# A vision tower's expert stage: the tiles shared by two experts as three passes, with GpSimd weighing and splitting them

### Which function is being tuned?

```python
expert_weights = jnp.einsum('bk,bke->be', topk_vals, pw[topk_idx])
h = jax.nn.gelu(jnp.einsum('bsd,edf->ebsf', x, W1) + b1[:, None, None, :], approximate=False)
out_e = jnp.einsum('ebsf,efd->ebsd', h, W2) + b2[:, None, None, :]
return jnp.einsum('be,ebsd->bsd', expert_weights, out_e)
```

### Which lines change?

The down product of a mixed tile becomes the same three passes as any other. GpSimd weighs a mixed tile twice from g: once into g_mix in float32, once into g_hi rounded to fp32r. VectorE subtracts the second from the first for g_lo. GpSimd also takes over the low part of z (`split_z`) for the next pair. VectorE's `weigh` is gone.

```diff
@@ -283,6 +283,7 @@
         w_hi_done, w_lo_done = sem("w_hi_done"), sem("w_lo_done")
         row_summed, second_gate, unit_weights_done = sem("row_summed"), sem("second_gate"), sem("unit_weights_done")
         zp_hi_done, zp_ready = sem("zp_hi_done"), sem("zp_ready")
+        pool_hi = sem("pool_hi")
         up_ready, gelu_done, act_hi, dve_hi, g_ready, down_done = \
             sem("up_ready"), sem("gelu_done"), sem("act_hi"), sem("dve_hi"), sem("g_ready"), sem("down_done")
         late_hi, late_lo = sem("late_hi"), sem("late_lo")
@@ -350,6 +351,7 @@
 
         ACT_HI = [s for s in range(HT) if not mixed(s) and s not in (3, 5)]
         DVE_HI = [3, 5]
+        POOL_HI = [s for s in range(HT) if mixed(s)]
 
         def hi_before(s, which):
 
@@ -548,15 +550,44 @@
             for k in range(2):
                 pool.wait_ge(h1_saved[k], 32 * ((DUOS + 1 - k) // 2))
 
+            def split_z(j):
+
+                b = j.k % 2
+                src = z2T[:, bass.ds(j.count(2, 0), 2), :].rearrange("p b t -> p (b t)")
+                pool.wait_ge(zp_hi_done, j.count(1, 1))
+                pool.tensor_tensor(zp_lo[:, b, :], src, zp_hi[:, b, :].bitcast(F32), ALU.subtract).then_inc(zp_ready, 1)
+
             def mlp(halves):
-                adds = adds_of(halves)
+                tiles, adds = halves * HT, adds_of(halves)
                 used = SLOTS + 1 if halves == 1 else WEIGHTS
+
+                def weigh(j, s):
+                    k = ring(j, s, halves, 4)
+                    pool.wait_ge(gelu_done, j.count(tiles, s + 1))
+                    pool.wait_ge(ewp_ready, j.count(1, 1))
+                    if not (j.first() and s < HT):
+                        pool.wait_ge(g_ready, j.count(tiles, s - HT + 1))
+                    pool.tensor_tensor(g_mix[:, s % 2, :].rearrange("p (b t) -> p b t", b=2),
+                                       g[:, k, :].rearrange("p (b t) -> p b t", b=2),
+                                       ewp[:, j.k % 2, slot_of(s), :].unsqueeze(2).to_broadcast([P, 2, PLACES]),
+                                       ALU.mult).then_inc(pool_hi, 1)
+                    if not (j.first() and s < 4):
+                        pool.wait_ge(down_done, j.count(tiles, s - 3))
+                    pool.tensor_tensor(g_hi[:, k, :].rearrange("p (b t) -> p b t", b=2),
+                                       g[:, k, :].rearrange("p (b t) -> p b t", b=2),
+                                       ewp[:, j.k % 2, slot_of(s), :].unsqueeze(2).to_broadcast([P, 2, PLACES]),
+                                       ALU.mult).then_inc(pool_hi, 1)
 
                 def pair(j):
 
                     if j.number() not in (0, 1):
                         pool.wait_ge(y_added, j.count(adds, -adds))
                     pool.tensor_copy(ewp[:, j.k % 2, 0:used, :], ewall[:, 0:used, bass.ds(j.count(2, 0), 2)]).then_inc(ewp_ready, 1)
+                    for s in range(tiles):
+                        if mixed(s):
+                            weigh(j, s)
+                        if s == 1 and not j.last():
+                            split_z(j.plus(1))
 
                 if halves == 2:
                     pool.wait_ge(late_hi, 2)
@@ -1020,12 +1051,8 @@
                         acc_free(j, s)
                     pe.wait_ge(g_ready, j.count(tiles, s + 1))
                     t, b = tile_of(s), ring(j, s, halves, 4)
-                    if mixed(s):
-                        mm = pe.matmul(acc(s)[:, 0:PT], w2_raw[:, t, :], g_mix[:, s % 2, :],
-                                       start=s % 2 == 0, stop=s % 2 == 1)
-                    else:
-                        mm = mm3(acc(s)[:, 0:PT], w2_hi[:, t, :], w2_lo[:, t, :], g_hi[:, b, :], g_lo[:, b, :],
-                                 s % 2 == 0, s % 2 == 1)
+                    mm = mm3(acc(s)[:, 0:PT], w2_hi[:, t, :], w2_lo[:, t, :], g_hi[:, b, :], g_lo[:, b, :],
+                             s % 2 == 0, s % 2 == 1)
                     mm.then_inc(down_done, 1)
 
                 def turn_y(j):
@@ -1319,28 +1346,17 @@
 
                 def take_lo(j, s):
                     b = ring(j, s, halves, 4)
-                    if s % HT in DVE_HI:
+                    src = g_mix[:, s % 2, :] if mixed(s) else g[:, b, :]
+                    if mixed(s):
+                        dve.wait_ge(pool_hi, j.count(2 * halves * len(POOL_HI), 2 * hi_before(s, POOL_HI) + 2))
+                    elif s % HT in DVE_HI:
                         dve.wait_ge(dve_hi, j.count(halves * len(DVE_HI), hi_before(s, DVE_HI) + 1))
                     else:
                         dve.wait_ge(act_hi, j.count(halves * len(ACT_HI), hi_before(s, ACT_HI) + 1))
                     if not (j.first() and s < 4):
                         dve.wait_ge(down_done, j.count(tiles, s - 3))
-                    dve.tensor_tensor(g_lo[:, b, :], g[:, b, :], g_hi[:, b, :].bitcast(F32),
+                    dve.tensor_tensor(g_lo[:, b, :], src, g_hi[:, b, :].bitcast(F32),
                                       ALU.subtract).then_inc(g_ready, 1)
-
-                def weigh(j, s):
-                    k = ring(j, s, halves, 4)
-                    dve.wait_ge(gelu_done, j.count(tiles, s + 1))
-                    dve.wait_ge(ewp_ready, j.count(1, 1))
-                    if halves == 2 and s >= HT:
-                        dve.wait_ge(down_done, j.count(tiles, s - HT + 1))
-                    elif not j.first():
-                        dve.wait_ge(down_done, j.count(tiles, s - HT + 1))
-                    for b in range(2):
-                        t = slice(b * PLACES, (b + 1) * PLACES)
-                        mul = dve.tensor_scalar(g_mix[:, s % 2, t], g[:, k, t], ewp[:, j.k % 2, slot_of(s), b:b + 1],
-                                                None, ALU.mult)
-                    mul.then_inc(g_ready, 1)
 
                 def add_y(j, group):
 
@@ -1371,12 +1387,7 @@
                                 add_y(j, group)
                             elif group <= 0 and group + 4 * halves < 4 * halves and not j.first():
                                 add_y(j.plus(-1), group + 4 * halves)
-                        if mixed(s):
-                            weigh(j, s)
-                        else:
-                            take_lo(j, s)
-                        if s == 1 and not j.last():
-                            split_z(j.plus(1))
+                        take_lo(j, s)
                         if s == 7 and not j.first():
                             add_h1(j.plus(-1))
                     if j.last():
```

### What did one profiled run look like?

How to read it: one execution, slowest core, us unless ns; L and a number is a source line. 1 busy time by engine, 2 the same in 40 slices (tenths; PEclk the granted TensorE clock), 3 DMA queues, 4 the chain that set the end, 5 groups by cost and what they waited for, 6 DMA issues and landing times.

```text
span 1019.5 us, 32834 instructions
## 1 busy us (share of the span) xinstructions
PE 987.8 (97%) x12537; PEld 931.4 (91%) x12537; DVE 717.6 (70%) x2226; ACT 708.2 (69%) x1525; POOL 227.2 (22%) x255
## 2 busy tenths in 40 slices
PE   7899999999999999999999999984999999999998
PEld 5799999999999999999999999983999999999997
DVE  2566666666666666666667777766688888888887
ACT  2666766676666666766666676672788888888885
POOL 3232333322223333232333322232000000000000
PEclk9999999999999999999999999995899999999999
DMA  9744424433441343244323330001011111111111
GB/s 177 118 85 105 85 49 87 90 78 65 87 85 44 74 84 67 44 84 86 66 52 82 67 64 10 14 12 27 17 36 45 49 47 38 41 47 47 38 41 51
DMA packets 120896, 63.33 MB, mean 62 GB/s; under 512 B 97179, under 2 KB 120504, under 8 KB 120760
## 3 DMA queue, kind: packets, MB, share of 16 engines
q1 hardware_dynamic: 120472, 60.98, 28.6%
q10 hardware_dynamic: 288, 0.46, 0.2%
HBM read 48.58 MB, written 12.85 MB: 60 GB/s over the span
## 4 chain that ended last, share of the span: by engine, by line
PE 95%; DVE 2%; ACT 1%; issue 1%; POOL 0%; DMA 0%; DVEq 0%; ACTq 0%
PE bank L819 13%; PE bank L768 10%; PE bank L770 10%; PE bank L769 10%; PE bank L915 9%; PE bank L806 6%; PE s_ps L879 5%; PE bank L902 5%; PE bank L889 4%; PE bank L1024 4%; PE bank L866 3%; PE s_ps L770 2%; PE s_ps L768 2%; PE s_ps L769 2%; PE bank L867 2%; PE bank L868 2%
## 5 line engine op out<-in xcount | busy, mean ns | idle before, releaser
L719 ACT ACTIVATE g<-bank,b_col 128x392 f32<-128x392 f32 x256 | 150.6, 589 | 53.2 <-PE bank L770 44.1
L520 POOL TENSOR_TENSOR sm<-sm,smax 128x512 f32<-128x512 f32 x98 | 100.3, 1044 | 389.6 <-DVE smax L1145 389.6
L1328 DVE TENSOR_TENSOR g_lo<-g,g_hi 128x392 fp32r<-128x392 f32 x192 | 108.4, 565 | 53.9 <-ACT g_hi L727 51.2
L648 ACT ACTIVATE pT<-bank 128x512 f32<-128x512 f32 x98 | 58.4, 596 | 120.2 <-PE bank L889 120.2
L819 PE MATMUL bank<-twT,xT 128*128 128x128 f32 x1176 | 140.0, 275 | 1.3 <-ACT xT L602 1.3
L819 PEld LDWEIGHTS bank<-twT,xT 128*128 128x128 f32 x1176 | 135.5, 192 | 1.8 <-ACT xT L602 1.5
L626 ACT ACTIVATE qk<-bank 128x512 f32<-128x512 f32 x196 | 113.2, 594 | 12.8 <-PE bank L770 1.5
L527 POOL TENSOR_TENSOR pe_<-pe_,sinv 128x512 f32<-128x512 f32 x98 | 100.3, 1044 | 93.3 <-DVE sinv L1151 93.3
L768 PE MATMUL bank<-zT_hi,qk_hi 128*128 128x256 f32 x392 | 114.7, 293 | 0.9 <-DVE zT_lo L1186 0.9
L770 PE MATMUL bank<-zT_lo,qk_hi 128*128 128x256 f32 x392 | 110.7, 282 | 0.0
L769 PE MATMUL bank<-zT_hi,qk_lo 128*128 128x256 f32 x392 | 110.6, 282 | 0.0
(11 more groups left out here) (154 smaller groups left out, 2341.4 us busy)
## 6 DMA issues: line engine op xcount, KB each, us to landing
xbuf<-in_x SPq DMA_DIRECT2D x78, 448.0 KB, 5.0
h_dram<-h SPq DMA_DIRECT2D x98, 64.0 KB, 2.1
h_in<-h_dram SPq DMA_DIRECT2D x64, 98.0 KB
out<-o_sb SPq DMA_DIRECT2D x64, 98.0 KB
xbuf<-in_x SPq DMA_DIRECT2D x6, 256.0 KB, 6.8
xbuf<-in_x SPq DMA_DIRECT2D x6, 192.0 KB, 5.9
w_raw<-in_L_ffn_W SPq DMA_DIRECT2D x2, 511.5 KB
w_raw<-in_L_ffn_W SPq DMA_DIRECT2D x2, 448.0 KB
```

Of the source, the lines that this page charges most:

```text
L520: pool.tensor_tensor(sm[:, e, :, :], sm[:, e, :, :], smax[:, e, :].unsqueeze(2).to_broadcast([P, HEADS, IMAGES]), ALU.subtract).then_inc(s ...
L719: act.activation(g[:, ring(j, s, halves, 4), :], bank[ring(j, s, halves, 3)][:, 0:PT], ACT.Gelu, bias=b1_col[:, t:t + 1]).then_inc(gelu_do ...
L1328: dve.tensor_tensor(g_lo[:, b, :], g[:, b, :], g_hi[:, b, :].bitcast(F32), ALU.subtract).then_inc(g_ready, 1)
```

### How long did it take before?

| what | value |
|---|---|
| time, median of 3 | 1022.47 us (1021.84 to 1024.2) |
| profiled execution: its own time, its span | 1021.49 us, 1019.5 us |
| busy in 800 to 850 us (50 us): TensorE, VectorE, ScalarE, GpSimd | 50.00, 40.34, 41.43, 2.27 us |
| granted TensorE clock in that stretch | 1.00 |
| VectorE's subtraction for g_lo (L1328) | 192 times, 565 ns each |
| TensorE's share of the chain that ended last | 95% |

### What was expected?

The prediction took TensorE to bound the expert stage. From 1022.5 us it took off 7.7 saved on TensorE and added 2 of stalls and 2 for the last pair: 1018.8 us, range 1014.5 to 1026.

### Did it help?

The edit cost 1.7% of the run time.

| what | before | after |
|---|---|---|
| time, median of 4 | 1022.15 us (1020.9 to 1024.2) | 1039.64 us (1038.72 to 1039.86) |
| ratio to before, 95% interval | | 1.0167 (1.0149 to 1.0185) |
| profiled execution: own time, span | 1021.49 us, 1019.5 us | 1038.72 us, 1037.0 us |
| a pair of images (spacing of the transposes of y, mean of 30) | 9.26 us | 9.65 us |
| from the last regular transpose of y to the end of the span | 7.9 us | 11.7 us |

The change makes the kernel slower by 1.7%. The loss is in every pair: 30 x 0.39 = 11.7 us. The last pair adds 3.8 us. The remaining 2.0 us lie ahead of the first transposes of y. Of these, 1.7 had arisen before the expert stage began, in a part where both kernels have the same instructions, so they aren't the change's.

A forecast was written before the change was run, and what follows sets the result against it.

The forecast's parts named there:

- TensorE saves 7.7 us: Expert stage, down products: three passes in place of a mixed tile's product save 0.12 us on each of 64 mixed tiles.
- A GpSimd pass takes 0.80 us, the four are done in 3.35 us: Weighing of mixed tiles: 0.80 us per 392-element pass, scaled from 1.044 for 512; four in series from 862.55 end near 865.9.
- 0.07 us of stall in each pair: Loop from gelu of tile 6 to the next: 9.0 to 9.15 us beside TensorE's 9.02, stalls 2 us in all.
- VectorE's load falls: VectorE in the expert stage: loses the weighing and the split of z, gains two subtractions; no size given.
- Two microseconds for the last pair: Last pair of images: no up products hide the detour through GpSimd, costing about 2 us.
- The strongest way to slower: GpSimd and VectorE on the same buffers: passes of 0.95 us, pair about 9.6, kernel about 1034; slower by over 0.2%: 0.22.

### Why the prediction failed

**Predicted: 1018.8 us, faster. Measured: 1039.64 us, slower by 1.7%.** The main cause is that GpSimd and VectorE block each other's operations in SBUF. This lengthens the four GpSimd passes that weigh the two mixed tiles from 3.3 to 4.1 us, in a series that TensorE waits for. With the four VectorE operations around these passes cut from 392 to 16 columns, and every operation of the series kept at full width, the kernel took 1018.4 us in place of 1039.6.

**TensorE saves 7.7 us: right.** With three fp32r passes for the mixed tiles as the only change, the kernel took 1015.6 against 1023.0 us, 7.35 us less, and a pair 9.01 in place of 9.26 us.

**A GpSimd pass takes 0.80 us, the four are done in 3.35 us: this is the step that failed.** The price of a pass by itself was nearly right: with VectorE out of the way a pass took 0.84 us, one followed the other after 0.80, and four took 3.27 us. Beside VectorE at work they took 0.90, 0.95, 1.16 and 1.16 us, 4.1 us in series. I scaled the price from a stage where a pass of 512 columns took 1.044 us, within 2 ns each time, and took that for a price under load. Now four passes come in a row while VectorE has a copy and three subtractions to do, and each engine's operation holds up the other's.

**0.07 us of stall in each pair: mis-sized.** The path itself, a ring that runs from one pair into the next, was named rightly (the mixed tiles are the last two, 6 and 7, of a pair's eight): the gelu of tile 6, four passes, the subtraction of step 7, h1, y, the next pair's tile 0, TensorE, gelu again. It was put at 9.0 to 9.15 us beside TensorE's 9.02. Measured from gelu to gelu it is 9.62 us; less the 0.83 us that the blocking adds to the passes, it would be about 8.8 us, an estimate from these traces, so it had 0.2 us of slack. The blocking used up this slack, and the rest went into the pair's time: 9.65 us, 0.64 above what TensorE needs. Over 30 pairs that is 19 us, not 2. With the blocking taken away there was no stall: a pair took 9.01 us.

**VectorE's load falls: wrong.** It has fewer instructions (85 against 101 in 50 us), but was busy 45.9 in place of 40.3 us, since the wait for the other engine counts as its own time. With five such GpSimd passes a pair added to the kernel before, their results read by nobody, VectorE was 99% busy and the kernel took 1058 us in place of 1023.

**Two microseconds for the last pair: too small, 3.8 us.** With VectorE's four operations cut to 16 columns it was still 2.8 us, so most of it is the length of the series.

**The strongest way to slower** was this very mechanism: the two engines hold each other up, a pass takes 0.95 us, and the kernel about 1034 us. The passes took 1.05 us on average, and slower had a chance of 0.22. That was too small for a ring whose slack was put at nothing.

The Trainium skill states the rule on its page "SBUF — State Buffer", section "SBUF: two separate sides": VectorE and GpSimd share a pair of SBUF ports as an exclusive lock, which a GpSimd operation holds for its whole length, as does a VectorE operation in a two-port mode or, against a GpSimd operation that reads SBUF, one with two SBUF inputs. The trace agrees, by the copy (0.36 us alone, 1.00 us beside a pass) and the subtraction (0.57 and 1.09 us), and by the additions with one input from PSUM, which kept their 0.68 and 0.75 us beside a pass.

### What carries over to other kernels?

Work moved from VectorE to GpSimd isn't off VectorE if both work on SBUF. Look at what VectorE does while a GpSimd pass runs: where it subtracts two SBUF operands, or copies or scales within SBUF, the two run one after the other (here 0.57 us became 1.09, and 0.84 became 1.16). Additions with an input from PSUM kept their time beside a pass. Before moving a step to a slower engine, add up the ring it stands in, from an operation to the same one in the next round, in the waiting engine's program order; once the ring is as long as the bound, every further tenth of a microsecond of contention is paid in each round. Fill an in-order engine's wait with its other work: with h1 and y added while VectorE would wait for GpSimd, 15 us came back. Don't take an engine's slack as free: with the split of z, 0.56 us a pair, put back on VectorE, the kernel took about 11 us more. By the traces it shifted which operations meet, which was not tried by itself.

### What did the runs show of the hardware?

- The blocking is by whole operations, not by bandwidth. A subtraction of 16 columns, 0.17 us alone, took 0.71 us beside a GpSimd pass and ended 0.03 us behind it; one of 392 columns, 0.57 us alone, ended 0.43 us behind the pass, and a copy of 0.36 us alone ended 0.22 us behind it. So about 0.14 us of a VectorE operation seems to be spent ahead of the blocked part, an estimate from these three differences.
- It works both ways: a pass of 0.84 us that met a subtraction took 1.16 us and ended 0.69 us behind it.
- A recorded duration holds the wait. Neither engine shows idle time for it, and no releaser is named for it: VectorE's busy share rose from 81 to 92% with fewer instructions.
